# A gated recurrence on one core: products of bf16 parts replaced by native fp32 products

### What is the reference?

```python
Wh, Wz = W[:, :D], W[:, D:]
leak = 1.0 - alpha
def step(h, z_t):
    gate = sigmoid(h @ Wh.T + z_t @ Wz.T + b)
    h_new = tanh(h * leak + gate * z_t)
    return h_new, h_new
_, hs = scan(step, h_t, x over time)
return x + hs
```

### What was edited?

All bf16 parts, their splits, the sum over parts and the identity products go. The weights, the input and the state stay fp32, and TensorE multiplies them as they are. For a block of 16 steps, a product of a row of the bias with ones opens each of four PSUM banks (two sets of four, by turns), the input product (one 128x128 block with 128 columns per step) is added on it, and the recurrent product of a step (16 blocks with 8 columns) is added onto that step's eight columns. Sigmoid reads these columns; gates and tanh arguments lie in SBUF. Cut to its core:

```diff
-    LEFT = [(2, 1, 2)]
-    PASSES = ([p for p in parts_of((0, 0), (1, 0), (2, 0), (3, 0), (0, 1), (1, 1), (2, 1)) if p not in LEFT]
-              + parts_of((0, 2), (0, 3), (1, 2), (1, 3)) + LEFT
-              + parts_of((2, 2), (2, 3), (3, 1), (3, 2), (3, 3)))
+    ORDER = [(0, 0), (1, 0), (0, 1), (1, 1), (2, 0), (3, 0), (0, 2), (0, 3), (1, 2), (1, 3),
+             (2, 1), (2, 2), (2, 3), (3, 1), (3, 2), (3, 3)]
...
-            def multiply_input(bank, parity, j, k):
-                for w in range(PARTS):
-                    for a in range(PARTS):
-                        mm = pe.matmul(bank[:, 0:BLK * B], w_block("z", w, j, k),
-                                       upper(xpart[:, parity, a, :, cols(k)]), ...
-            def open_step(slot):
-                for j in chunks:
-                    pe.matmul(part_sets(j), ident[:], upper(zpart[:, parity, s, :, cols(j)]), ...
+            def open_sums(parity, j):
+                pe.matmul(sums[parity][j][:, 0:BLK * B], bias_row[:, j * P:(j + 1) * P], ones[:],
+                          start=True, stop=False, skip_group_check=True)
+            def multiply_input(parity, j, k):
+                pe.matmul(sums[parity][j][:, 0:BLK * B], w_block("z", j, k), xbuf[:, parity, :, cols(k)],
+                          start=False, stop=(k == CH - 1), skip_group_check=True).then_inc(in_mm, 1)
...
-                    for i, (j, k, w) in enumerate(PASSES):
+                    for i, (j, k) in enumerate(ORDER):
+                        if j not in opened:
+                            pe.wait_ge(gated[j], now + 1)
                         if k == arrived:
-                            pe.wait_ge(h_split[k], now + 1)
-                        mm = pe.matmul(part_sets(j), w_block("h", w, j, k), upper(hist[:, before, :, cols(k)]), ...
+                            pe.wait_ge(h_full[k], now + 1)
+                        mm = pe.matmul(sums[parity][j][:, s * B:(s + 1) * B], w_block("h", j, k),
+                                       hist[:, before, cols(k)], ...
+                    if has_block(last, parity, 1):
+                        j, k = divmod(s, CH)
+                        if k == 0:
+                            open_sums(1 - parity, j)
+                        multiply_input(1 - parity, j, k)
...
             def sigmoid(j, ...):
-                act.wait_ge(pre_sum[j], now + 1)
-                nc.scalar.activation(gate_pairs(j)[:, 1::2], aux[j][:, SUM_AT:SUM_AT + B], ACT.Sigmoid)\
+                act.wait_ge(gate_mm[j], now + 1)
+                nc.scalar.activation(gate_pairs[j][:, 1::2], sums[parity][j][:, s * B:(s + 1) * B], ACT.Sigmoid)\
...
                     sigmoid(0) sigmoid(1)
-                    sigmoid(2) tanh(0) sigmoid(3) tanh(1) tanh(2) tanh(3)
+                    tanh(0) sigmoid(2) tanh(1) sigmoid(3) tanh(2) tanh(3)
...
         (VectorE, per step)
-            sum_sets(j), mix(j), second_part(j), third_part(j) for four j; leak_times_h; split_x
+            mix(j) for four j; then h * leak for the next step, when all four h_full have come
```

More of the change, by code:

```diff
@@ L28, in cond_resid_kernel @@
     fp32 = mybir.dt.float32
-    bf16 = mybir.dt.bfloat16
     ALU = mybir.AluOpType
     ACT = mybir.ActivationFunctionType
-    AX = mybir.AxisListType
     P = 128
@@ L38, in cond_resid_kernel @@
     T = x.shape[1] // COLS
-    PARTS = 3
     BLK = 16
@@ L42, in cond_resid_kernel @@
     BODIES = T // BODY
-    WARM_UP = 40
     PIECE = BLK // CH
+    WARM_UP = 24
     assert CH == 4 and PIECE == CH and T % BODY == 0 and BODIES >= 2
     chunks = range(CH)
-    def parts_of(*blocks):
-        return [(j, k, w) for j, k in blocks for w in range(PARTS)]
-    LEFT = [(2, 1, 2)]
-    PASSES = ([p for p in parts_of((0, 0), (1, 0), (2, 0), (3, 0), (0, 1), (1, 1), (2, 1)) if p not in LEFT]
-              + parts_of((0, 2), (0, 3), (1, 2), (1, 3)) + LEFT
-              + parts_of((2, 2), (2, 3), (3, 1), (3, 2), (3, 3)))
-    assert sorted(PASSES) == [(j, k, w) for j in chunks for k in chunks for w in range(PARTS)]
-    FINAL = {j: max(i for i, p in enumerate(PASSES) if p[0] == j) for j in chunks}
-    SUM_AT, GATE_AT, ARG_AT, AUX_COLS = 0, B, 3 * B, 5 * B
+    ORDER = [(0, 0), (1, 0), (0, 1), (1, 1), (2, 0), (3, 0), (0, 2), (0, 3), (1, 2), (1, 3),
+             (2, 1), (2, 2), (2, 3), (3, 1), (3, 2), (3, 3)]
+    assert sorted(ORDER) == [(j, k) for j in chunks for k in chunks]
+    FINAL = {j: max(i for i, p in enumerate(ORDER) if p[0] == j) for j in chunks}
     def cols(j):
@@ L69, in cond_resid_kernel, with sb @@
     with ctx:
[L70 to L74, removed]
+        def sb(name, shape):
+            return ctx.enter_context(nc.sbuf_tensor(name, shape, fp32))
         def sem(name):
             return ctx.enter_context(nc.semaphore(name))
-        w_whole = {m: sb(f"w{m}_whole", [P, CH, CH * P], fp32) for m in "zh"}
-        w_rest = {m: sb(f"w{m}_rest", [P, CH, CH * P], fp32) for m in "zh"}
@@ L83, in cond_resid_kernel @@
[L83 to L99, removed]
+        w = {m: sb(f"w{m}", [P, CH, CH * P]) for m in "zh"}
+        bias_row = sb("bias_row", [P, CH * P])
+        ones = sb("ones", [P, BLK * B])
+        alpha_s = sb("alpha_s", [P, CH])
+        leak = sb("leak", [P, COLS])
+        xbuf = sb("xbuf", [P, 2, BLK, COLS])
+        zu = sb("zu", [P, BODY, COLS, 2])
@@ L102, in cond_resid_kernel @@
+        hist = sb("hist", [P, BODY, COLS])
+        ybuf = sb("ybuf", [P, 2, BLK, COLS])
+        gate_pairs = [sb(f"gate_pairs{j}", [P, 2 * B]) for j in chunks]
+        arg_pairs = [sb(f"arg_pairs{j}", [P, 2 * B]) for j in chunks]
+        sums = [[ctx.enter_context(nc.psum_tensor(f"sums{parity}{j}", [P, 512], fp32)) for j in chunks]
+                for parity in range(2)]
         loaded_w = {m: [sem(f"loaded_w{m}{j}") for j in chunks] for m in "zh"}
         loaded_c = sem("loaded_c")
+        loaded_bias = sem("loaded_bias")
@@ L104, in cond_resid_kernel @@
         loaded_x = [sem(f"loaded_x{i}") for i in range(2)]
         stored_y = [sem(f"stored_y{i}") for i in range(2)]
[L106 to L110, removed]
+        bias_clear = sem("bias_clear")
+        ones_ready = sem("ones_ready")
         leak_link = sem("leak_link")
-        aux_clear = sem("aux_clear")
-        x_rest = sem("x_rest")
@@ L114, in cond_resid_kernel @@
-        x_split = sem("x_split")
         in_mm = sem("in_mm")
-        in_full = sem("in_full")
-        in_rest = sem("in_rest")
-        in_split = sem("in_split")
         z_copied = sem("z_copied")
@@ L122, in cond_resid_kernel @@
         gate_mm = [sem(f"gate_mm{j}") for j in chunks]
-        pre_sum = [sem(f"pre_sum{j}") for j in chunks]
         gated = [sem(f"gated{j}") for j in chunks]
@@ L126, in cond_resid_kernel, with w_block @@
         h_full = [sem(f"h_full{j}") for j in chunks]
-        h0_rest = sem("h0_rest")
-        h_rest = [sem(f"h_rest{j}") for j in chunks]
-        h_split = [sem(f"h_split{j}") for j in chunks]
         block = ctx.enter_context(nc.Block())
[L133 to L149, removed]
+        def w_block(m, j, k):
+            return w[m][:, j, k * P:(k + 1) * P]
         def x_steps(at):
             return bass.ds(at * COLS, BLK * COLS)
-        def input_product(s):
-            m = (s + CH) % BLK
-            return m // CH, m % CH, 1 if s + CH < BLK else 2
         def has_block(last, parity, ahead):
@@ L176, in load_x @@
             def load_x(t, parity):
-                sp.dma_start(xpart[:, parity, 0], x[:, x_steps(t)].rearrange("p (t c) -> p t c", c=COLS))\
+                sp.dma_start(xbuf[:, parity], x[:, x_steps(t)].rearrange("p (t c) -> p t c", c=COLS))\
                     .then_inc(loaded_x[parity], 16)
-            sp.dma_start(w_whole["z"][:, 0], wz[:, 0:CH * P]).then_inc(loaded_w["z"][0], 16)
+            sp.dma_start(w["z"][:, 0], wz[:, 0:CH * P]).then_inc(loaded_w["z"][0], 16)
             load_x(0, 0)
-            for m, w, first in (("z", wz, 1), ("h", wh, 0)):
-                for j in range(first, CH):
-                    sp.dma_start(w_whole[m][:, j], w[:, j * CH * P:(j + 1) * CH * P]).then_inc(loaded_w[m][j], 16)
+            for j in range(1, CH):
+                sp.dma_start(w["z"][:, j], wz[:, j * CH * P:(j + 1) * CH * P]).then_inc(loaded_w["z"][j], 16)
+            for j in chunks:
+                sp.dma_start(w["h"][:, j], wh[:, j * CH * P:(j + 1) * CH * P]).then_inc(loaded_w["h"][j], 16)
             load_x(BLK, 1)
@@ L207, in _ @@
         def _(pool):
-            pool.memset(ident[:], 0.0).then_inc(zeroed, 1)
+            pool.memset(bias_row[:], 0.0).then_inc(bias_clear, 1)
+            pool.memset(ones[:], 1.0).then_inc(ones_ready, 1)
+            pool.wait_ge(bias_clear, 1)
+            pool.dma_start(bias_row[0:1, :], bias).then_inc(loaded_bias, 16)
             pool.memset(leak[:], 0.0).then_inc(leak_link, 1)
@@ L212, in _ @@
             pool.memset(ybuf[:, 0, 1], 0.0).then_inc(summed_y, BLK)
[L214 to L219, removed]
```

(254 more changed lines are left out.)

### What does the profiler show before the change?

How to read it: one execution, slowest core, us unless ns; L and a number is a source line. 1 busy time by engine, 2 the same in 40 slices (tenths; PEclk the granted TensorE clock), 3 DMA queues, 4 the chain that set the end, 5 groups by cost and what they waited for, 6 DMA issues and landing times.

```text
span 2258.0 us, 162741 instructions
## 1 busy us (share of the span) xinstructions
PE 2064.0 (91%) x62504; PEld 1955.2 (87%) x62504; DVE 2058.4 (91%) x17923; ACT 1298.7 (58%) x8721; POOL 333.7 (15%) x785
## 2 busy tenths in 40 slices
PE   8999999999999999999999999999999999999987
PEld 8888888888888888888888888888888888888886
DVE  8999899999999999999999999999999999999988
ACT  5555555555555555555555555555555555555554
POOL 3111111111111111111111111111111111111110
PEclk9999999999999999999999999999999999999995
DMA  1000000000000000000000000000000000000000
GB/s 55 23 23 14 23 17 20 23 14 23 23 14 23 14 23 23 13 23 23 14 23 14 23 23 14 23 21 16 23 14 23 23 14 23 18 18 23 14 18 13
DMA packets 20724, 45.68 MB, mean 20 GB/s; under 512 B 2608, under 2 KB 2608, under 8 KB 20016
## 3 DMA queue, kind: packets, MB, share of 16 engines
q1 hardware_dynamic: 19584, 35.66, 4.7%
q10 hardware_dynamic: 432, 0.02, 0.0%
HBM read 18.89 MB, written 16.78 MB: 16 GB/s over the span
## 4 chain that ended last, share of the span: by engine, by line
DVE 46%; PE 39%; ACT 8%; issue 7%; DMA 0%; POOLq 0%; DVEq 0%
PE set_bank L339 38%; DVE aux_bank L534 20%; DVE aux_bank L524 15%; ACT aux_bank L409 8%; DVE aux_s L534 4%; DVE hist L471 4%; DVE hist L477 4%; PE in_bank L293 1%; PE set_bank L302 0%; DMA wz_whole<-wz_dram 0%; DVE wz_rest L454 0%; DVE wh_rest L454 0%; DVE zpart L500 0%; DVE wz_part L459 0%; DVE xpart L466 0%
## 5 line engine op out<-in xcount | busy, mean ns | idle before, releaser
L339 PE MATMUL set_bank<-hist,wh_part 128*128 128x24 bf16 x49152 | 1405.4, 173 | 173.4 <-DVE hist L477 163.7
L339 PEld LDWEIGHTS set_bank<-hist,wh_part 128*128 128x128 bf16 x49152 | 1306.6, 96 | 270.2 <-DVE hist L477 262.4
L409 ACT ACTIVATE aux_bank<-aux_bank 128x8 f32<-128x8 f32 x3072 | 497.8, 162 | 894.4 <-DVE aux_bank L524 894.3
L524 DVE TENSOR_REDUCE aux_bank<-set_bank 128x8 f32<-128x24 f32 x3072 | 588.7, 192 | 180.6 <-PE set_bank L339 147.9
L293 PE MATMUL in_bank<-xpart,wz_part 128*128 128x128 bf16 x9072 | 677.0, 218 | 0.0
L477 DVE TENSOR_TENSOR hist<-hist 128x8 f32<-128x8 f32 x4092 | 616.0, 162 | 0.0
L534 DVE TENSOR_TENSOR_SCAN aux_bank<-aux_bank,zu 128x16 f32<-128x16 f32 x3072 | 594.8, 194 | 1.7
L471 DVE TENSOR_TENSOR hist<-hist 128x8 f32<-128x8 f32 x4092 | 575.6, 161 | 0.0
L415 ACT ACTIVATE hist<-aux_bank 128x8 f32<-128x8 f32 x3072 | 539.3, 176 | 51.8
L293 PEld LDWEIGHTS in_bank<-xpart,wz_part 128*128 128x128 bf16 x9072 | 522.6, 96 | 0.0
L248 POOL TENSOR_TENSOR zpart<-zpart 128x128 f32<-128x128 f32 x504 | 201.8, 400 | 883.7 <-DVE zu L481 878.7
(11 more groups left out here) (31 smaller groups left out, 67.1 us busy)
## 6 DMA issues: line engine op xcount, KB each, us to landing
xpart<-x_dram SPq DMA_DIRECT2D x64, 256.0 KB, 2.7
y_dram<-ybuf SPq DMA_DIRECT2D x64, 256.0 KB, 2.2
wz_whole<-wz_dram SPq DMA_DIRECT2D x4, 256.0 KB, 4.7
wh_whole<-wh_dram SPq DMA_DIRECT2D x4, 256.0 KB, 5.9
alpha_s<-alpha_dram ACTq DMA_DIRECT2D x1, 2.0 KB, 4.0
hist<-h_dram ACTq DMA_DIRECT2D x1, 16.0 KB, 4.4
bias_s<-bias_dram ACTq DMA_DIRECT2D x1, 2.0 KB, 4.7
```

Source lines behind the costliest of these rows:

```text
L339: mm = pe.matmul(part_sets(j), w_block("h", w, j, k), upper(hist[:, before, :, cols(k)]), start=False, stop=(i == FINAL[j]), skip_group_ch ...
L409: nc.scalar.activation(gate_pairs(j)[:, 1::2], aux[j][:, SUM_AT:SUM_AT + B], ACT.Sigmoid)\
L524: dve.tensor_reduce(aux[j][:, SUM_AT:SUM_AT + B], part_sets(j).rearrange("p a c -> p c a"), AX.X, ALU.add).then_inc(pre_sum[j], 1)
```

### How long did it take before?

| | before |
|---|---|
| time, median of 3 runs (lowest to highest) | 2257.53 us (2256.87 to 2259.84) |
| span of the profiled execution | 2258.0 us |
| mean granted TensorE clock | 0.980 |
| TensorE matmul busy | 2064.0 us, 91%, 62504 passes |
| VectorE busy | 2058.4 us, 91% |
| ScalarE busy | 1298.7 us, 58% |
| GpSimd busy | 333.7 us, 15% |
| chain that ended last | DVE 46%, PE 39%, ACT 8%, issue 7% |

### Did it help?

The kernel now needs 233.8% more time.

The changed kernel takes 7544.85 us (median of 4 runs, 7541.87 to 7544.87) against 2258.69 us before: 3.338 times as long, 95% interval 3.333 to 3.344. The profiled execution spans 7543.0 us. From its page: busy time, the granted clock in 40 slices, the chain that ended last by engine and line, and the costliest groups (busy us, mean ns of one, idle before).

A forecast was written before the change was run, and what follows sets the result against it. TensorE was to bound each step: 1.63 us recurrent, 0.22 input and 0.055 bias make 1.91 us; with 0.1 us lost per step, 1,024 steps and 25 us of start, 2080 us, 8 in 10 between 1850 and 3930.

The forecast's parts named there:

- The relief of VectorE and ScalarE: Recurrence loop: reduction (192 ns) and two subtractions (about 162 ns each) leave; ScalarE keeps some 1.7 us, so TensorE decides.
- If a native product costs four such passes: Recurrent product on TensorE: each native fp32 block costs four bf16 spacings of 25.5 ns, sixteen blocks 1.63 us a step.
- The input product's 0.22 us and the bias product's 0.055 us per step: TensorE, per step: input product 0.22 us; bias product, every fourth step, 0.055 us on average.
- Fp32 weights load at half the bf16 speed: Rival, TensorE weight loads: a block costs eight spacings, the step 3.8 us, 3920 us in all; slower overall had 0.47.

### Why was the prediction wrong?

**The main cause.** The change replaced three bf16 passes of 25.5 ns per weight block by one native fp32 product that consists of two passes, each paid by its fp32 weight load: 112 ns at full clock (2.4 GHz) whether 8 or 128 columns stream. And since the recurrent passes stream only 8 columns, the granted clock fell to 0.50 (1.2 GHz) and each took 213 ns. A block went from 76.5 ns to 427 ns, and a step from 2.15 us to 7.25 us, all of it TensorE. Both halves were shown apart: with the recurrent products streaming 128 columns, and the same products and waits otherwise, the clock stayed at full and the kernel took 3963 us; with the weight blocks cut to half their columns a pass took 105 ns in place of 213 at the same clock; and with bf16 passes back in the recurrent product alone the kernel took 2070 us. So about 1700 us of the loss (3963 - 2259) are the cycles of the fp32 passes, less what the shorter loop saves, and 3580 us (7545 - 3963) the clock.

**The relief of VectorE and ScalarE: right.** The prediction said that the reduction and the two subtractions leave the loop and that TensorE then decides. VectorE fell from 91% to 13% busy, ScalarE has 1303 us of work, and TensorE is 100% of the chain. That the shorter loop is worth something is seen where TensorE is cheap: with bf16 passes in the recurrent product the changed program took 2070 us, 8.5% less than the kernel before, at half clock. TensorE was busy 2052.5 of 2068.2 us there, against 2064.0 of 2258.0 us before: nearly all of the gain is time in which TensorE no longer waits. That run leaves out the lower parts, and the splitting that they would need, so it is no price of a complete kernel.

**"If a native product costs four such passes": the step that failed first.** The prediction took four spacings of bf16 passes, 102 ns, for a native block. At full clock the block measured 224 ns: two passes of 112 ns. The 25.5 ns spacing of passes with bf16 weights was the wrong yardstick for a native pass, which goes with the fp32 weight columns it loads. The input product's 0.22 us and the bias product's 0.055 us per step came out as forecast at full clock (0.224 and 0.056), since they were priced by passes of 55 ns, four of which happen to equal two of 112.

The Trainium skill, "TensorE: Matmul & The Clock Gate", section on weight-path perf modes, says that fast weight load is off for fp32; the trace agrees in its direction, with 112 ns against 25.5 ns at full clock. The Trainium skill, "FP8 and Floating Point Precision", section TensorE Precision Notes, says true fp32 takes four passes through the array; the trace shows two records per product, each with a weight load, and cannot show what happens inside one.

**"Fp32 weights load at half the bf16 speed", 3920 us: near at full clock, in part by luck.** The prediction's strongest argument for a slower kernel put a block at eight spacings, 204 ns, and the step at 3.8 us. With the clock held at full by wider streams the step took (3963 - 14)/1024 = 3.86 us on average. That the weights set the price was right, and the prediction had not built its sum on it. The number is closer than its terms: sixteen blocks cost 3.58 us where it had 3.26, and the input and bias products 0.28 us where it had doubled them to 0.55, so two errors nearly cancel. Nor was it four passes at half speed: the trace has two, each 4.4 times the bf16 spacing (112 against 25.5 ns).

**The clock: missing, and the larger part of the loss.** Every term was worked out from rows at a granted clock near 1.00, and the range ended at 3930 us, about the price of that slower kernel at full clock. A fall of the clock was put at nothing, without a reason; it cost 3580 us. The trace of before held a warning: in its last 20 steps, without the 128-column input products, the clock fell to 0.50, though TensorE also waited more there. It did not hurt, because 48 bf16 passes took 1.46 us against 1.37. The fp32 passes went from 112 to 213 ns, so they follow the clock nearly in full.

The Trainium skill, "TensorE: Matmul & The Clock Gate", section What's actually happening, says the clock gate follows how busy the array has recently been. In the trace the clock fell, and stayed low, while the records show TensorE 100% busy; the wider stream at the same busy share brought it back, so the busy time in the records did not tell the clock here.

### What carries over to other kernels?

When few columns stream past many weights, price TensorE by its weight loads and not by its products: a native fp32 block here cost 224 ns at full clock, three bf16 passes 76.5 ns. Before a sum is made at full clock, look up the granted clock of a stretch whose passes stream as few columns as the new ones will, and ask whether the passes get longer when it falls. Where a full TensorE shows a clock of 0.50, widening the stream at no cost in passes is worth a trial: here it took 47% off the changed kernel.

### What did the runs show of the hardware?

- An fp32 pass costs the same with 8 and with 128 streamed columns: 112 ns at a clock of 1.00, 213 ns at 0.50. It goes with the weight columns: 105 ns for 64 of them at a clock of 0.50. At 1.2 GHz, 213 ns are 256 cycles, two per weight column; at 2.4 GHz, 112 ns are 269, a little more.
- TensorE that is 100% busy in the records can sit at half clock for nearly a whole kernel: 7537.7 us busy at a mean clock of 0.501 with 8-column recurrent passes, against 3953.4 us at full clock with the same instructions and wider streams.
- The spacing of bf16 passes of 24 columns hardly moves with the clock: 25.5 ns at 1.00 and about 27 ns at 0.50, (1.46 - 0.18)/47. Passes of 8 columns were 25.1 ns apart at 1.00, (1.35 - 0.17)/47, and 27.7 ns at 0.50.
- At the very start of a kernel the spacing tells more than the granted clock: the changed kernel's 128-column warm-up passes between 2 and 6 us (20 loads in 4.39 us) are about 213 ns apart, as later at 0.50, though the clock reads 1.00 there. Why it does is not shown.
